# Attention with small heads: the half value step between the two score rows of a tick, and the maxima at its end

### What is the reference?

```python
def _L1_attn_ref(x, attn_qkvw, attn_qkvb, attn_ow, attn_ob):
    HEADS = 32
    B, S, H = x.shape            # 1, 1024, 512
    hd = H // HEADS              # 16
    scale = 1.0 / np.sqrt(hd)
    qkv = x @ attn_qkvw + attn_qkvb
    ...
    scores = jnp.einsum('bhqd,bhkd->bhqk', q, k) * scale
    probs = jax.nn.softmax(scores, axis=-1)
    ctx = jnp.einsum('bhqk,bhkd->bhqd', probs, v)
    ...
    return ctx @ attn_ow + attn_ob
...
xn = _layernorm(x, axis=-1)
x = x + _L1_attn_ref(xn, ...) + _L1_ffn_ref(xn, ...)
```

### What was edited?

Within a tick the list had: first score row, maxima, second score row, half value step. It now has: first score row, half value step, second score row, maxima. The copy of the finished values (OT, ScalarE) moves along with the value step, and the steps that make the shifts out of the maxima (SHIFT, SHT) with the maxima. The waits in each step are unchanged, and so is the number of instructions.

```diff
                 if 0 <= s < NQ * TICKS:
                     att.append(("ST", slot, 2 * rel))
+                if s >= 2 and (s - 2) // 2 < 2 * NT * NQ:
+                    n, k = divmod((s - 2) // 2, 2 * NT)
+                    att.append(("PV", n, k // NT, k % NT, s % 2))
+                    if k % NT == NT - 1 and s % 2:
+                        att.append(("OT", n, k // NT))
+                if 0 <= s < NQ * TICKS:
+                    att.append(("ST", slot, 2 * rel + 1))
                 if tick < NQ * TICKS:
                     att.append(("MAX", tick // TICKS, tick % TICKS))
                     if tick % TICKS == TICKS - 1:
                         att.append(("SHIFT", tick // TICKS))
                 if tick >= TICKS and tick % TICKS == 1 and tick // TICKS <= NQ:
                     att.append(("SHT", tick // TICKS - 1))
-                if 0 <= s < NQ * TICKS:
-                    att.append(("ST", slot, 2 * rel + 1))
-                if s >= 2 and (s - 2) // 2 < 2 * NT * NQ:
-                    n, k = divmod((s - 2) // 2, 2 * NT)
-                    att.append(("PV", n, k // NT, k % NT, s % 2))
-                    if k % NT == NT - 1 and s % 2:
-                        att.append(("OT", n, k // NT))
```

### What did one profiled run look like?

How to read it: one execution, slowest core, us unless ns; L and a number is a source line. 1 busy time by engine, 2 the same in 40 slices (tenths; PEclk the granted TensorE clock), 3 DMA queues, 4 the chain that set the end, 5 groups by cost and what they waited for, 6 DMA issues and landing times.

```text
span 1937.3 us, 26814 instructions
## 1 busy us (share of the span) xinstructions
PE 1781.5 (92%) x10344; PEld 1227.9 (63%) x10344; DVE 1051.8 (54%) x1691; ACT 805.3 (42%) x1665; POOL 574.2 (30%) x465
## 2 busy tenths in 40 slices
PE   5788899899999899899899899989899999999998
PEld 4676686686686687677677677667666444434444
DVE  6245445445535535535535544555555887869831
ACT  2015415505504514513523522532000676758764
POOL 2335424424524533533533532533100100000300
PEclk9989999999999999999999999999999999989999
DMA  4101201201100200200110101021200222204001
GB/s 145 33 1 39 71 1 39 71 1 39 55 17 28 66 17 12 71 28 11 55 44 11 55 28 52 23 98 34 43 1 0 51 34 35 44 2 67 23 2 44
DMA packets 35563, 72.30 MB, mean 37 GB/s; under 512 B 6768, under 2 KB 10096, under 8 KB 35440
## 3 DMA queue, kind: packets, MB, share of 16 engines
q1 hardware_dynamic: 35440, 70.60, 13.1%
HBM read 55.63 MB, written 2.10 MB: 30 GB/s over the span
## 4 chain that ended last, share of the span: by engine, by line
PE 81%; DVE 8%; ACT 6%; issue 3%; POOL 1%; DMA 1%; ACTq 0%; SPq 0%; DVEq 0%
PE big L231 11%; PE big L233 10%; PE big L232 10%; PE cb L1407 9%; PE cb L1600 7%; PE tb L1584 7%; PE tb L1394 5%; PE cb L231 4%; PE cb L233 4%; PE cb L232 4%; PE big L1498 3%; ACT prob L1039 3%; DVE nmax L745 2%; DVE st_w L627 1%; PE big L1382 1%
## 5 line engine op out<-in xcount | busy, mean ns | idle before, releaser
L1203 POOL TENSOR_TENSOR prob<-prob,prec 128x640 f32<-128x640 f32 (+7 forms) x256 | 293.0, 1148 | 432.2 <-DVE prec L718 430.5
L900 DVE TENSOR_REDUCE mpart<-big 128x2 f32<-128x1024 f32 x256 | 311.1, 1225 | 79.9 <-PE big L1498 78.8
L1152 ACT ACTIVATE prob<-tb 128x512 f32<-128x512 f32 x512 | 278.9, 596 | 110.4 <-PE tb L1584 104.5
L1407 PE MATMUL cb<-pT,v 128*128 128x512 f32 (+3 forms) x768 | 308.7, 488 | 0.9
L1039 ACT ACTIVATE prob<-big,nmax 128x640 f32<-128x640 f32 (+7 forms) x256 | 188.6, 739 | 146.0 <-DVE nmax L745 145.1
L745 DVE TENSOR_REDUCE nmax<-big 128x1 f32<-128x640 f32 (+7 forms) x256 | 192.0, 753 | 62.5 <-PE big L1382 58.8
L1394 PE MATMUL tb<-ident,prob 128*128 128x128 f32 x1152 | 190.6, 276 | 31.4 <-DVE pT L759 31.4
L231 PE MATMUL big<-kT_hi,qT_hi 128*128 128x512 f32 (+3 forms) x384 | 187.3, 488 | 33.8 <-ACT prob L1039 32.3
L1584 PE MATMUL tb<-qst,kst 50*128 50x512 f32 x512 | 204.7, 477 | 0.9 <-ACT prob L1152 0.7
L1498 PE MATMUL big<-kst,qst 48*128 48x512 f32 x512 | 179.8, 459 | 3.9 <-DVE mpart L900 3.6
L231 PE MATMUL big<-w_hi,xnT_hi 128*128 128x512 f32 (+1 forms) x512 | 173.7, 339 | 10.3 <-POOL wo_lo L1177 9.5
(11 more groups left out here) (229 smaller groups left out, 3165.5 us busy)
## 6 DMA issues: line engine op xcount, KB each, us to landing
st_codes<-in_qkv_codes SPq DMA_DIRECT2D x32, 384.0 KB, 3.2
st_scales<-in_qkv_scales SPq DMA_DIRECT2D x32, 384.0 KB, 3.9
st_codes<-in_o_codes SPq DMA_DIRECT2D x32, 256.0 KB, 2.6
st_scales<-in_o_scales SPq DMA_DIRECT2D x32, 256.0 KB, 3.3
qst<-comp_hi SPq DMA_DIRECT2D x64, 64.0 KB, 2.4
kst<-comp_hi SPq DMA_DIRECT2D x64, 64.0 KB, 2.5
x<-in_x SPq DMA_DIRECT2D x4, 512.0 KB, 5.4
wqk_f<-in_wqk SPq DMA_DIRECT2D x4, 512.0 KB, 4.4
```

What stands on the lines that cost most here:

```text
L900: V.tensor_reduce(mpart[:, m % 2, 2 * p:2 * p + 2, i, kc:kc + 1], bank[:].rearrange("p (h n) -> p h n", h=2), AXX, ALU.max, negate=True).t ...
L1152: A.activation(prob[:, kb % NPK, h], tb[use % 2][:], ACT.Exp, scale=SCALE1).then_inc(S["exp1_done"], 1)
L1203: G.tensor_tensor(p, p, prec[:, k:k + 1].to_broadcast([P, n]), ALU.mult).then_inc(S["norm_done"], 1)
L1407: T.matmul(cb[u % 2][:, lo:], v0[:, j], pT[:, n % NPT, lo:], start=j == 0, stop=j == CH * (c + 1) - 1).then_inc(S["step_done"], 1)
```

### How fast was the old version?

| what | value |
|---|---|
| median of three runs | 1937.61 us |
| profiled execution, its time and its span | 1939.27 us, 1937.3 us |
| TensorE matmuls busy, over the span | 1781.5 us (92%) |
| VectorE busy, over the span | 1051.8 us (54%) |
| ScalarE busy, over the span | 805.3 us (42%) |
| score rows with exponentials, first to last start | 1513.5 to 1922.5 us |
| from 1600 to 1700 us: TensorE, VectorE, ScalarE busy | 98.01, 81.68, 71.88 us of 100 |

### What was expected?

TensorE runs without gaps, ScalarE and VectorE nearly as full. Two ticks take 1.12 + 0.57 + 0.66 + 0.57 = 2.92 us against 2.67; 98 x 0.25 = 24 us, taken as 22 for transposes: 1960 us, range 1943 to 1977.

### What happened to the run time?

The edit cost 3.2% of the run time.

The changed kernel takes 2000.97 us (median of 4 runs) against 1936.46 us (median of 4) for the kernel before. One of its four runs, at 2051.42 us, was a slow one with a lower granted clock (0.958, the others 0.986 to 0.990); the ratio without it is 1.0324, 95% interval 1.0303 to 1.0344, so the change costs some 63 us. The forecast was 1960 us, with 1977 us as the upper end of the range.

The account below looks back on a forecast made before the run.

Parts of the forecast that it names:

- The wait of the value step: In even ticks TensorE stands some 0.46 us at a block's first half value step: exponential after 1.12 us, work fills 0.66.
- 98 pairs of ticks: Tick pairs left without projection or output product; each takes 2.92 us against 2.67, 0.25 us lost, 24 us in all.
- 32 ticks carry a projection and 28 an output product, which fill the gap: Of 256 ticks, those whose other TensorE work fills the value step's wait; left out of the 98 pairs that lose time.
- hide a little: Transposes on TensorE hide a little of the 24 us loss, so 22 us is taken.
- The gain that it set against the wait: Today's delayed second score row, 0.42 us ahead of its value step, is won back within the 2.92 us for two ticks.
- The other side: Exponential in time after all: every tick 1.23 us, 20 us won, to 1917 us; faster by over 0.2% given 0.13.

### Why was the prediction right in direction and missed the size?

In each tick of the attention, TensorE makes two score rows (matmuls over 50 of its rows, each in one half of them), two matmuls of the same kind for the maxima, and one half value step, which multiplies the exponentials that ScalarE makes of the score rows.

- **Slower, by two costs and not one.** The change cost some 63 us (1.0324 times the 1936.46 us of the kernel before). Nearly all of it, 62 us, lies in the stage with the small heads: 28 in ticks without other work, where the value step waits for ScalarE, and 33 in ticks that carry full-row matmuls, where half-row matmuls that had overlapped now stand alone. Each trace has some 13.6 us at half clock in this stage, before in the first kind of tick and after in the second; without it the shares would be, by estimate, 32 and 28. The prediction had only the first cost.
- **The wait of the value step: the mechanism was right, and its size a little low.** The prediction said that the first half value step of a block, moved close behind the last exponential that it needs, would stand some 0.46 us in every even tick, and that 98 pairs of ticks would lose 0.25 us each, 22 to 24 us. A pair took 2.99 us instead of 2.67, so 0.32: the value step began 1.18 us behind the start of the score row, not 1.12. The prediction took a quarter of a run of four exponentials, 0.58 us, for one of them; in the trace the one that is waited for takes 0.60, and the step starts 0.05 us behind its end. Thirteen ticks lost more (1.98 to 1.99 us): in them ScalarE also copies finished values. TensorE stood 32.4 us for these exponentials in all, before 1.2. With every value step one tick later the wait was gone, and the time fell to 1972.8 us, 28 us less.
- **The step that failed: "32 ticks carry a projection and 28 an output product, which fill the gap".** They filled the gap and were then counted at no cost; that the transposes "hide a little" failed in the same way, as the 19 further ticks that carry one without a projection or output product pay as much. In all these ticks the order first score row, value step, second score row, maxima, full-row work puts full-row matmuls on both sides of the first score row. Two score rows, in opposite halves of TensorE's rows, pass in 0.43 us if they stand together (in the kernel before they start at 1880.83, the next step at 1881.26), and one alone takes the same 0.43 (in the changed kernel 1942.24 to 1942.67). So each such tick pays 0.41 to 0.43 us: output product 1.90 to 2.31, projection 2.13 to 2.56, turn of the values 1.83 to 2.24. In a plain tick the maxima and the next first score row are neighbours, and nothing is lost.
- **That this is the second cause was shown by moving that work alone.** In the changed kernel with the value steps a tick later and the full-row work directly behind the value step, so that score rows and maxima stand together again, the kernel took 1935.8 us, 37 us less than without that move (34 between the fastest runs) and 0.9975 of the kernel before. And in the kernel before, with its old order, the same work but for the turn of the values, put between the two score rows, cost 16 to 20 us (1956.8 us) although no value step waited.
- **The gain that it set against the wait came.** Before, every other tick took 1.43 us instead of 1.24, as its second score row came late; in the changed kernel the ticks that do not wait take 1.24, and those that wait 1.75.
- **The other side.** The case in which every tick falls to 1.23 us did not come about, even with the value step's wait removed: a score row then waits in every other tick again, as it did before the change (1.24 and 1.43 us).

The Trainium skill, "TensorEngine Tiling (Array Packing)", section Key Properties, says that tiles of the array work independently of each other, and that a change of the tiling mode makes TensorE drain. The trace agrees with the first: two score rows in 0.43 us, the time of one. With the second it agrees in kind: of three full-row matmuls in the kernel before, the third starts 0.23 us behind the second (1882.17 to 1882.40), but the second, behind the first one of that shape, 0.34 us (1881.83 to 1882.17), and the score row behind the third 0.32 us (1882.40 to 1882.72). How much of a lone row's 0.42 us is its own work and how much the two changes of shape was not tried.

### What carries over to other kernels?

Where small matmuls overlap in parts of TensorE's array, their neighbours are part of their price: list what stands on either side of each in every kind of tick, the rare kinds too, before a reordering is priced. Work that fills a wait is not thereby free; look at what it parts. And for each consumer that moves up, count the distance to its producer in the new order and compare it with the producer's latency in the trace: here 0.66 us of work against 1.18.

### What did the runs show of the hardware that was not expected?

A score row alone between full-row matmuls holds TensorE for 0.42 to 0.43 us, nearly twice the distance of like matmuls (0.23 us), and two in opposite halves of the rows, side by side, hold it no longer.

The profile of the changed kernel also has a stretch at half clock, 1909.8 to 1923.4 us (granted clock 0.50, the level of 1.2 GHz); three output product ticks there took 4.03, 4.03 and 4.78 us instead of 2.31, 2.31 and 2.71. The profile of the kernel before has one of the same length, 1709.5 to 1723.1 us, and the one with every value step a tick later one of 17 us, from 1877.7 us; the other three have none between 1520 us and the last score row. It explains little of the difference between the kernels before and after, but it shifts some 5 us between kinds of ticks and between single runs. In the 6 us ahead of it TensorE's matmuls were busy 5.22 us in the changed kernel and 5.09 in the one before. What sets it off was not tried.

```profile
1910.00:1914.00 4.00, 4.00 (x14) 1.60 (x13) 0.00 (x0) 1.22 (x3) 0.00 (x0) 0.50 0.00 0
1914.00:1918.00 4.00, 4.00 (x14) 1.60 (x13) 0.00 (x0) 1.79 (x3) 0.00 (x0) 0.50 0.00 0
```

These are windows of the changed kernel; the columns are the stretch, its length, the busy time of TensorE, its weight loads, VectorE, ScalarE and GpSimd, each with its number of instructions, then the granted clock, the DMA share and GB/s.
